# Routed rows scattered to a DRAM room per expert and back, in a transformer block of attention and mixture of experts

### What is the reference?

```python
mod = (_silu(c) @ wmod).reshape(8, 6, 1, -1)
sa, ca, ga, sb, cb, gb = (mod[:, i] for i in range(6))      # ga, gb: held at 0.25 or more in size
h = _layernorm(x) * (1 + ca) + sa
x = x + ga * attention(h, w_qkv, w_out, ln_scale, ln_bias)   # 16 heads of 16, causal, (q k)**4
h = _layernorm(x) * (1 + cb) + sb
# routed experts, tokens t = 2048, experts e = 64, K = 6, inner width 176
probs = softmax(h @ gate_w.T)
topk_w, topk_idx = top_k(probs, 6);  topk_w = topk_w / sum(topk_w)
y = silu(einsum('th,eih->tei', h, w1));  y = einsum('tei,ehi->teh', y, w2)
routed = einsum('teh,te->th', y, combine)                    # combine: topk_w at topk_idx
g, u = split(h @ shared_gate_up.T);  shared = (silu(g) * u) @ shared_down.T
out = x + gb * (routed + shared)
```

### What was edited?

Each batch's normed rows get seven further columns (the row numbers of the token's six choices in their experts' rooms, and the token's number) and are scattered six times, once per choice, into `expert_inputs`, where every expert has a room of 17 times 128 rows. GpSimd issues these scatters during attention; the slots are computed batch by batch. The first 128 rows of every room are zeroed early by SyncE. The scale and shift of the normed rows go from GpSimd to VectorE. A tile is then loaded by SyncE as one run of 128 rows, from a start row that is read with its expert's number; the last tile of an expert starts early enough to lie inside its rows, so tiles may overlap. VectorE works out, for each row of a tile, where the row belongs among the 2048 x 6 choices (three small instructions), and GpSimd scatters the tile's results there; rows that another tile also holds get a number that is out of bounds and are not written. The last stage loads six rows per token as plain runs; the gating and the residual go from VectorE to GpSimd, the output stores from SyncE to ScalarE, and the shares of the choices are computed during the first 22 tiles of the loop. The core of the diff:

```diff
...
 PARTS = 4
 SLOT_TILES = -(-ROUTED_TILES // RING) * RING
+ROOM = TOK // P + 1
+CAP = ROOM * P
+W = E + TOPK + 1
+NO_ROW = 1 << 20
...
-        h2 = early("h2", [P, 2, TPB, E])
+        h2 = early("h2", [P, 3, TPB, W])
...
-            def keep_h2(b):
-
-                sp.wait_ge(s_h2, b + 1)
-                sp.dma_start(h2_dram[b * N:(b + 1) * N, :].rearrange("(t p) f -> p t f", p=P),
-                             h2[:, b % 2, :, :]).then_inc(s_h2d[b % 2], 16)
...
+            sp.wait_ge(s_zero, 1)
+            room = x_dram.rearrange("(e r) w -> r e w", r=CAP)
+            for e in range(0, NEXP, 8):
+                sp.dma_start(room[0:P, e:e + 8, :],
...
+            def rows_of(at, slot):
+                sp.dma_start(xg[:, slot, :], x_dram[bass.ds(at, P), :]).then_inc(s_xg[slot], 16)
...
+            for slot in range(RING):
+                sp.dma_start(*weights(expert[slot], slot)).then_inc(s_w2[slot], 16)
+            start = eight(tile_regs[0:1, 0, 1, :])
+            for i in range(3):
+                sp.wait_ge(s_xs[i], 16 * TPB * TOPK * len(range(i, B, 3)))
+            for slot in range(RING):
+                rows_of(start[slot], slot)
...
+            flat = tile_regs[0:1, :, :, :].rearrange("a q k s -> a (q k s)")
+            with sp.Fori(1, SLOT_TILES // RING) as r:
+                expert = [nc.s_assert_within(e, 0, NEXP - 1) for e in eight(flat[:, bass.ds(2 * RING * r, RING)])]
+                start = eight(flat[:, bass.ds(2 * RING * r + RING, RING)])
+                for slot in range(RING):
+                    tile = RING * r + slot
+                    then(sp, s_xt, tile - RING + 1)
+                    then(sp, s_dest, tile - RING + 1)
+                    rows_of(start[slot], slot)
                     then(sp, s_m1, tile - RING + 1)
-                sp.dma_start(w1b[:, slot, :, :].rearrange("p c i -> p (c i)"), w1_t[bass.ds(e, 1)].rearrange("a p n -> p (a n)"))\
-                    .then_inc(s_w1[slot], 16)
-                if rnd is not None:
...
+            for part in range(PARTS):
+                sp.wait_ge(s_yd[part], 16 * (SLOT_TILES // PARTS))
+            for i in range(TILES):
+                if i >= TPG:
+                    sp.wait_ge(s_acc, i - TPG + 1)
+                sp.dma_start(yg[:, i % TPG, :, :].rearrange("p k f -> p (k f)"),
+                             y_dram[i * P * TOPK:(i + 1) * P * TOPK, :].rearrange("(p k) f -> p (k f)", k=TOPK))\
+                    .then_inc(s_yg[i % TPG], 16)
...
+            def positions(b):
+
+                pe.wait_ge(s_chosen, b + 1)
+                if b == 0:
+                    pe.wait_ge(s_hT, 4 * 4)
+                if b + 2 < B:
+                    pe.wait_ge(s_gated, b + 2)
+                o = PS[:, side_bank(b), 0:TPB * NEXP]
+                at = slice(TPB * b * NEXP, TPB * (b + 1) * NEXP)
+                mm(o, H("before"), mask[:, at], start=True, stop=False)
+                mm(o, H("ones"), cum[:, at], start=False, stop=False)
+                mm(o, H("tile_rows", NEXP), H("room", NEXP).unsqueeze(1).broadcast_to([NEXP, TPB, NEXP]),
+                   start=False, stop=True).then_inc(s_pos, 1)
...
-            def collect(n, b, first=False, final=False):
-                pe.wait_ge(s_hot, n + 1)
-                pe.wait_ge(s_ahot, n + 1)
-                pe.wait_ge(s_phot, n + 1)
-                for k in range(TOPK):
-                    last = mm(PS[:, 3, 0:SLOT_TILES], hot_s[:, b, k, :], hot_g[:, b, k, :],
-                              start=(first and k == 0), stop=(final and k == TOPK - 1))
-                last.then_inc(s_hotm, 1)
...
+            def slots(b):
+
+                tiles_ = slice(TPB * b, TPB * (b + 1))
+                eights = slot8[:, tiles_, :].rearrange("p t k -> p (t k)")
+                dve.wait_ge(s_pos, b + 1)
+                v.scalar_tensor_tensor(out=pos1[:, tiles_, :].rearrange("p t e -> p (t e)"),
+                                       in0=PS[:, side_bank(b), 0:TPB * NEXP], scalar=1.0,
+                                       in1=mask[:, TPB * b * NEXP:TPB * (b + 1) * NEXP],
+                                       op0=ALU.add, op1=ALU.mult).then_inc(s_posr, 1)
+                dve.wait_ge(s_posr, b + 1)
+                for t in range(TPB):
+                    ins = v.max(slot8[:, TPB * b + t, :], pos1[:, TPB * b + t, :])
+                link(ins)
+                v.tensor_scalar(h2[:, b % 3, :, E:E + TOPK], slot8[:, tiles_, 0:TOPK], -1.0, 0.0, ALU.add, ALU.max)
+                v.tensor_copy(h2[:, b % 3, :, E + TOPK:W], C("token_row")[:, tiles_].unsqueeze(2))
+                v.tensor_scalar(slot_i[:, 8 * TPB * b:8 * TPB * (b + 1)], eights, -1.0, 0.0, ALU.add, ALU.max)\
+                    .then_inc(s_slots, 1)
...
+            def destination(tile, slot, rnd):
+                at = bass.ds(tile, 1)
+                dve.wait_ge(s_xg[slot], 16 * (rnd + 1))
+                v.tensor_scalar(hit[:, slot, :], xg[:, slot, E:E + TOPK], row_all[:, at], None, ALU.is_gt)\
+                    .then_inc(s_hit, 1)
+                dve.wait_ge(s_hit, tile + 1)
+                v.tensor_reduce(rank[:, slot:slot + 1], hit[:, slot, :], AX_X, ALU.add).then_inc(s_rank, 1)
+                dve.wait_ge(s_rank, tile + 1)
+                v.scalar_tensor_tensor(out=dest[:, slot:slot + 1], in0=rank[:, slot:slot + 1],
+                                       scalar=xg[:, slot, E + TOPK:W], in1=row_base[:, at],
+                                       op0=ALU.add, op1=ALU.add).then_inc(s_dest, 1)
...
                     v.tensor_tensor(comb[:, :, :], comb[:, :, :], mx[:, :].unsqueeze(2).broadcast_to(wide), ALU.mult)\
                         .then_inc(s_share, 1)
+                else:
+                    weight((step - 5) // 3, (step - 5) % 3)
+
+            def weight(k, part):
+                if part == 0:
+                    ins = v.tensor_tensor(ex[:, :, :], pos1[:, :, :], slot8[:, :, k:k + 1].broadcast_to(wide), ALU.is_equal)
+                elif part == 1:
+                    ins = v.tensor_tensor(ex[:, :, :], ex[:, :, :], comb[:, :, :], ALU.mult)
+                else:
+                    ins = v.tensor_reduce(wk[:, k, :], ex[:, :, :], AX_X, ALU.add)
+                ins.then_inc(s_share, 1)
 
             def two_before(r, q):
                 return RING * q + r - 2, RING // PARTS * q + (r - 2) // PARTS, (r - 2) % PARTS
...
+            def less_max(b):
+
+                group = lg[:, TPB * b * NEXP:TPB * (b + 1) * NEXP].rearrange("p (t e) -> p t e", e=NEXP)
+                pool.wait_ge(s_chosen, b + 1)
+                g.tensor_tensor(group, group, mx[:, TPB * b:TPB * (b + 1)].unsqueeze(2).broadcast_to([P, TPB, NEXP]),
+                                ALU.subtract).then_inc(s_ls, 1)
+
+            def scatter_x(b, t, k):
+
+                at = 8 * (TPB * b + t) + k
+                if b == 0 and t == 0 and k == 0:
+                    pool.wait_ge(s_room, 16 * NEXP // 8)
+                pool.wait_ge(s_h2, b + 1)
+                pool.wait_ge(s_slots, b + 1)
+                g.indirect_dma_start(out=x_dram, out_offset=bass.IndirectOffsetOnAxis(ap=slot_i[:, at:at + 1], axis=0),
+                                     in_=h2[:, b % 3, t, :], in_offset=None).then_inc(s_xs[b % 3], 16)
...
             scale_k(0, 0)
...
-                if due(h, 18) is not None:
-                    shift(g, pool, due(h, 18))
-
-            pool.wait_ge(s_lg, B)
-            pool.wait_ge(s_mask, 1)
-            lg3 = lg[:, :].rearrange("p (t e) -> p t e", e=NEXP)
-            g.tensor_tensor(lg3, lg3, mx[:, :].unsqueeze(2).broadcast_to([P, TILES, NEXP]), ALU.subtract)\
-                .then_inc(s_ls, 1)
-
...
-            def gather(index, slot):
-                g.indirect_dma_start(out=xg[:, slot, :], out_offset=None, in_=h2_dram,
-                                     in_offset=bass.IndirectOffsetOnAxis(ap=index, axis=0)).then_inc(s_xg[slot], 16)
...
-            def choices(i, b):
-                g.tensor_copy(ki[:, b, :], idx[:, bass.ds(8 * i, TOPK)]).then_inc(s_ki, 1)
-                then(pool, s_ki, i + 1)
-                for k in range(TOPK):
-                    g.indirect_dma_start(out=yg[:, b, k, :], out_offset=None, in_=y_dram,
-                                         in_offset=bass.IndirectOffsetOnAxis(ap=ki[:, b, k:k + 1], axis=0))\
-                        .then_inc(s_yg[b], 16)
...
+                if due(h, 26) is not None:
+                    less_max(due(h, 26))
+                for lag in range(28, 36):
+                    if due(h, lag) is not None:
+                        for n in range(3 * (lag - 28) // 2, 3 * (lag - 27) // 2):
+                            scatter_x(due(h, lag), n // TOPK, n % TOPK)
+
+            def scatter_y(tile):
+                pool.wait_ge(s_yb, tile + 1)
+                pool.wait_ge(s_dest, tile + 1)
+                g.indirect_dma_start(out=y_dram, out_offset=bass.IndirectOffsetOnAxis(ap=dest[:, tile % RING:tile % RING + 1], axis=0),
```

(169 more changed lines are left out.)

290 lines of the change are left out of this document (108 added, 182 removed).

### What did one profiled run look like?

One profiled execution on the slowest core, in us unless ns is written; L12 is line 12 of the kernel. 1 busy time (PEld: TensorE's weight loads), 2 busy tenths in 40 slices (PEclk: granted clock), 3 DMA queues, 4 the chain that ended last, 5 costly groups with the idle time before them and its releaser, 6 DMA issues.

```text
span 808.5 us, 16086 instructions
## 1 busy us (share of the span) xinstructions
PE 637.9 (79%) x4209; PEld 484.8 (60%) x4209; DVE 413.9 (51%) x1028; ACT 220.6 (27%) x480; POOL 389.9 (48%) x573
## 2 busy tenths in 40 slices
PE   2999999998764357999999999999695997847320
PEld 2456666556543136998988888888595974414110
DVE  2457586786753794433433333333232359745453
ACT  2156557546531481121111111111111110000000
POOL 0024144352531376656556556555444217767774
PEclk9999999999985557999999999999989898987665
DMA  7001011101110544999999999999999843433332
GB/s 273 0 1 56 1 41 41 40 1 41 40 53 13 128 122 124 296 298 309 299 311 308 282 309 288 299 289 301 236 255 209 245 139 91 117 104 111 111 109 79
DMA packets 85728, 128.71 MB, mean 159 GB/s; under 512 B 12376, under 2 KB 61240, under 8 KB 85696
## 3 DMA queue, kind: packets, MB, share of 16 engines
q1 hardware_dynamic: 50368, 73.75, 29.6%
q0 software_dynamic: 12288, 33.57, 15.9%
q10 hardware_dynamic: 23040, 20.98, 8.0%
HBM read 103.06 MB, written 25.20 MB: 159 GB/s over the span
## 4 chain that ended last, share of the span: by engine, by line
PE 40%; POOL 16%; issue 13%; DVE 11%; DMA 9%; SPq 7%; ACT 2%; POOLq 1%; DVEq 0%; ACTq 0%
POOL yg L1609 11%; PE PS L777 10%; PE PS L788 8%; DMA w1b<-w_t 7%; SPq L418 3%; POOL xg L1587 3%; PE PS L488 3%; PE PS L604 2%; PE PS L766 2%; DVE hot_g L1387 2%; PE PS L627 2%; SPq L426 2%; SPq L422 2%; PE PS L500 2%; PE PS L509 1%
## 5 line engine op out<-in xcount | busy, mean ns | idle before, releaser
L1587 POOL DMA_INDIRECT xg<-h_rows,ti x152 | 149.6, 984 | 122.0 <-POOL ti L1596 95.1
L777 PE MATMUL PS<-xgT,w1b 128*88 128x128 f32 x1280 | 172.8, 279 | 19.0 <-DMA w1b<-w_t 17.8
L1412 DVE COPY yb<-PS 128x256 f32<-128x256 f32 x160 | 68.0, 425 | 219.2 <-PE PS L788 199.5
L777 PEld LDWEIGHTS PS<-xgT,w1b 128*88 128x88 f32 x1280 | 149.4, 160 | 29.1 <-issue 22.6
L788 PE MATMUL PS<-w2b,hx 88*128 88x256 f32 x640 | 166.1, 382 | 0.0
L1049 ACT ACTIVATE hx<-PS 88x256 f32<-88x256 f32 x160 | 60.8, 380 | 293.4 <-PE PS L777 290.2
L788 PEld LDWEIGHTS PS<-w2b,hx 88*128 88x128 f32 x640 | 109.8, 192 | 9.1
L1609 POOL DMA_INDIRECT yg<-expert_rows,ki x96 | 96.3, 1003 | 37.4 <-issue 24.4
L1540 POOL TENSOR_SCALAR_AFFINE_SELECT s<-s 128x512 f32<-128x512 f32 x64 | 41.3, 648 | 112.4 <-ACT s L932 110.7
L1405 DVE COPY xgT<-PS 128x256 f32<-128x256 f32 x160 | 66.6, 416 | 9.0 <-PE PS L766 8.0
L766 PE MATMUL PS<-cs,xg 128*128 128x128 f32 x320 | 62.9, 278 | 4.6 <-DMA xg<-h_rows,tok_of 4.5
(11 more groups left out here) (155 smaller groups left out, 773.9 us busy)
## 6 DMA issues: line engine op xcount, KB each, us to landing
w1b<-w_t SPq DMA_DIRECT2D x160, 176.0 KB
w2b<-w_t SPq DMA_DIRECT2D x160, 176.0 KB
expert_rows<-yb ACTq DMA_DIRECT2D x160, 128.0 KB
mod_row<-modulation_rows SPq DMA_DIRECT2D x8, 512.0 KB, 4.2
xg<-h_rows,ti POOLq DMA_INDIRECT x152, 5.8
h_rows<-h SPq DMA_DIRECT2D x8, 256.0 KB, 2.2
out<-acc SPq DMA_DIRECT2D x16, 128.0 KB, 2.3
x_all<-x SPq DMA_DIRECT2D x1, 1536.0 KB, 12.2
```

The lines of the kernel that those rows point to most:

```text
L777: last = mm(PS[0:IP, 4 + b, i * P:(i + 1) * P], w1b[:, slot, c, i * IP:(i + 1) * IP], xgT[:, b, c, :], start=(c == 0), stop=(c == EC - 1))
L1412: v.tensor_copy(yb[:, part, :], PS[:, 6 + b, 0:E]).then_inc(s_yb, 1)
L1587: g.indirect_dma_start(out=xg[:, slot, :], out_offset=None, in_=h2_dram, in_offset=bass.IndirectOffsetOnAxis(ap=index, axis=0)).then_inc(s ...
```

### How fast was the old version?

| | us |
|---|---|
| median of 3 runs | 813.94 |
| lowest and highest of them | 807.96, 817.28 |
| the profiled execution, its own time | 810.27 |
| the profiled execution, its span | 808.5 |
| busy in the span: PE, DVE, POOL, ACT | 637.9, 413.9, 389.9, 220.6 |

### What was predicted before the run?

Four stages, each with its own limit: VectorE replacing GpSimd in the last, TensorE and the DMA engines in the loop. 814 less 65, 20 and 8, plus 10, gave 731 us; range 698 to 772.

### Faster or slower?

Change in run time: +3.3%.

With the change the kernel takes 841.38 us, the median of 4 runs (839.96 to 843.40), where the kernel before took 815.61 beside it: a ratio of 1.033, 95% interval 1.026 to 1.041. It is slower, by 26 us in the medians. The profiled execution took 843.40 us, its span is 841.3.

The account below looks back on a forecast made before the run.

Parts of the forecast that it names:

- the expert loop: Expert loop: TensorE 275 of 294 us busy, DMA engines at 0.95; VectorE and GpSimd have room; net 8 us saved.
- plain loads in place of gathers at the end: Last stage: plain loads replace 96 gathers, VectorE takes over as limit; estimated 85 us, a saving of 65.
- 20 us are saved between attention and the loop: From 262 to 311 us: one-hots and their product go; counting, last scatters and loading stay, 29 us, saving 20.
- attention pays 10 us: Attention: twelve scatters per batch fit on GpSimd but delay the masks, and VectorE gets the shift; 10 us lost.
- The strongest way to slower: Scatter costs double a gather, 2.8 us: GpSimd paces the loop at 450 us, attention waits, some 860 in all; slower 0.05.

### Why was the prediction wrong?

The forecast was 731 us, 83 saved; the kernel got 26 us slower. The main cause is SyncE's instruction time in the expert loop, of which the prediction had no term. The change gave SyncE a third DMA issue per tile (the rows, which GpSimd had gathered) and a second register per tile (the start row beside the expert). A round of eight tiles then takes it 21.8 us, 14.4 for 24 issues with the instructions between them and 7.4 for register loads and range checks, in which it issues nothing; TensorE needs 8 x 1.96 = 15.7 where nothing is late. With only the row loads and their registers moved to ScalarE's queue the kernel took 751.5 us in place of 841.4, with the loop down from 428 to 337 us, and so was faster than before by 8%. With only the loading and checking of the eight expert numbers per round taken out it took 762.7; with half of the weights' bytes it stayed at 838.0. The Trainium skill, "DMA: Bandwidth & Descriptors", section "Rules for kernel authors", says of spreading DMAs over engines that it doesn't help bandwidth: "it only saves sequencer issue time". The runs agree on the second half, 91 us of the loop for the same 140.5 MB; the first half no run here tests.

- The step that failed is that of the expert loop: "The loop is TensorE at 275 of 294 us busy with the DMA engines at 0.95", followed by checks of VectorE and GpSimd alone, "Net, 8 us saved". Measured were +79. Every engine was priced but the one whose work is not counted as busy. With the row loads moved off SyncE the loop took 337 us against 349 before, so VectorE and GpSimd did have the room that the step gave them. That these 12 us are the bytes saved isn't shown: SyncE had been short of time before the change too, as the rows below show, and in that run it waits for TensorE, 58.7 us in the loop. The page of before held the warning: its chain gave SyncE's queue 7% of the span. Restricted to SyncE, a stretch of the chain of the kernel before reads so (L418 reads an expert's number, L422 and L426 issue the weights):

```profile
440.82 0.35 SPq L426
...
441.32 0.67 SPq L418
442.02 0.15 SPq L418
...
442.56 0.34 SPq L422
...
443.09 0.35 SPq L426
```

From one second issue to the next are 2.27 us here, where the read takes 0.67 us; with the more common read of 0.43 us it is some 2.03. Over 23 tiles, by SyncE's timeline, it comes to 2.09 us each:

```profile
400.94 0.35 SPq L426 DMA_DIRECT2D w2b<-w_t  x1
...
449.10 0.35 SPq L426 DMA_DIRECT2D w2b<-w_t  x1
```

That is more than TensorE's 1.96 and hardly less than the loop's 2.18 us per tile, and SyncE waited only 4.4 us in all from 330 to 650 us. So it was nearly the limit before the change, and had no room for another issue of some 0.6 us. Whether it set the pace before was not tried.

- That plain loads in place of gathers at the end save 65 us: right in mechanism, 55 measured. The last stage took 93 us, not 85. The estimate took VectorE as its only limit after the first products; the chain alternates between TensorE's shared expert and VectorE's sums, 19.6 us per group of four tiles.
- That 20 us are saved between attention and the loop, where one-hot matrices had found the slots' tokens: 14 measured. The one-hots went as forecast, but the last batch's scatters queued behind the earlier ones: GpSimd issued nearly back to back from 258 to 314 us, the last batch's slots were ready at 288.7 us, and its twelve scatters, 1.27 us apart, began only at about 299.5 (eleven steps back from the last one at 313.5).
- That attention pays 10 us, by scatters that delay the masks and by the shift on VectorE: it paid 23 by the last logits, and the blame was on the wrong one of the two. The end of the scores came 22 us later than before the change. With all scatters behind attention that shrank by 1.6 us; with the scale and shift given back to GpSimd on top of that, by another 14.4; with the slots taken out of attention instead, by 3.9. So the scale and shift, 10.3 us of VectorE's time in the six batches before that point, cost more than their own time, though VectorE was only 70% busy there (104 of 150 us). Why more is open; whether they cost as much with the scatters in place was not tried.
- The strongest way to slower had been a scatter of 2.8 us. It took 1.0 us plus 0.3 of issue, and GpSimd idled before its scatters in the loop, 261 us of it for VectorE's copies of the results: the kernel got slower by another way than the one that the prediction feared.

### What carries over to other kernels?

Price every queue of a loop, the one that only issues DMAs too: count its issues, register loads and range checks per tile, and hold their sum against the tile's time; a small share of such a queue in the chain of waits of a tuned loop can mean that it has no room left. When data comes late, look first at when it was asked for: here the rows landed 3.1 us after their issue, and one run with half of the weights' bytes showed that the transport was not what was slow. And a wait that an engine shows in its order is worth only what a run without it gives back; VectorE's wait for the product that gives the slots looked like 18 us, and taking it out of attention with the slots gave 4.

### What did the runs show of the hardware?

A DMA issue occupied SyncE for 0.33 us, but with the register and semaphore instructions around it three of them took 1.8 us, 0.6 each. A load of eight numbers from a tile into SyncE's registers took 0.52 to 1.15 us, and each number another 0.25 us with its range check. Rows that were out of bounds in a scatter cost no bytes: GpSimd's queue moved 25.6 MB, and 12,288 result rows of 1,024 bytes with 12,288 normed rows of 1,052 are 25.5, although 20,480 result rows were offered.

A scatter of normed rows on GpSimd took 0.96 us in the median, but up to 2.16 where it started while VectorE's product over 1,152 columns ran, as the second one in this stretch of the change's timeline:

```profile
228.41 0.96 POOL L1544 DMA_INDIRECT expert_inputs<-h,slot_i  x1 [0.31 <-issue]
...
230.72 1.36 DVE L1263 TENSOR_TENSOR s<-s 128x1152 f32<-128x1152 f32 x1 [3.25 <-POOL s L1527]
230.78 2.15 POOL L1544 DMA_INDIRECT expert_inputs<-h,slot_i  x1 [0.17 <-issue]
```

The Trainium skill, "SBUF — State Buffer", section "Who interferes with whom", states that a VectorE instruction with two SBUF inputs contends with a GpSimd instruction that reads SBUF. The trace agrees: the nine scatters that started with 0.9 us or more of that product left took 1.77 to 2.16 us, and each ended 0.84 to 0.86 us after the product's end (the one above at 232.93, the product at 232.08), as if held up until then; the product itself took no longer, 1.35 to 1.36 us. With the scatters behind attention the slowest of 96 took 1.17 us.
